# Queries read in PSUM, gate times root on GpSimd, and a moved table wait, in a fused attention and expert kernel

**Trace summary.** One profiled execution on the slowest core, in us unless ns is written; L12 is line 12 of the kernel. 1 busy time (PEld: TensorE's weight loads), 2 busy tenths in 40 slices (PEclk: granted clock), 3 DMA queues, 4 the chain that ended last, 5 costly groups with the idle time before them and its releaser, 6 DMA issues. The chain is left out here.

```text
span 527.4 us, 13035 instructions
## 1 busy us (share of the span) xinstructions
PE 472.0 (90%) x2879; PEld 346.0 (66%) x2880; DVE 395.0 (75%) x1301; ACT 363.8 (69%) x971; POOL 305.0 (58%) x287
## 2 busy tenths in 40 slices
PE   8798888888888887767999999999999999898892
PEld 2344444444444443467999999999999999795330
DVE  2999999999999999876677766666666645452775
ACT  4688888888888888554556665556665656453596
POOL 0005777777777777767765555555555664442740
PEclk9999999999999999788999999999999999999997
DMA  5555666666444443124332232222222222123994
GB/s 190 173 177 186 199 201 201 202 201 199 160 160 163 160 141 127 49 78 124 111 106 78 81 81 72 74 81 80 76 81 77 77 63 59 47 56 107 368 358 134
DMA packets 53848, 70.60 MB, mean 134 GB/s; under 512 B 8346, under 2 KB 32029, under 8 KB 53808
## 3 DMA queue, kind: packets, MB, share of 16 engines
q1 hardware_dynamic: 45392, 53.17, 32.8%
q0 software_dynamic: 8416, 16.99, 9.7%
HBM read 43.56 MB, written 27.03 MB: 134 GB/s over the span
## 5 line engine op out<-in xcount | busy, mean ns | idle before, releaser
L483 POOL DMA_INDIRECT expert_rows<-yres,slot x128 | 152.7, 1193 | 94.2 <-issue 79.3
L501 POOL DMA_INDIRECT expert_out<-yo,fdst x135 | 134.9, 999 | 98.0 <-ACT yo L688 70.3
L918 PE MATMUL ps<-w2s,kv 128*128 x1080 | 135.9, 278 | 0.3 <-issue 0.2
L918 PEld LDWEIGHTS ps<-w2s,kv 128*128 128x128 f32 x1080 | 128.5, 193 | 2.0 <-issue 1.4
L688 ACT ACTIVATE yo<-ps,fw 128x128 f32<-128x128 f32 x135 | 43.4, 364 | 84.4 <-PE ps L918 79.6
L903 PE MATMUL ps<-xb,state_r 128*128 128x256 f32 x672 | 93.4, 288 | 1.0 <-issue 1.0
L675 ACT ACTIVATE kv<-ps 128x512 f32<-128x512 f32 (+1 forms) x158 | 84.9, 539 | 11.5 <-PE ps L899 4.8
L903 PEld LDWEIGHTS ps<-xb,state_r 128*128 128x128 f32 x672 | 83.4, 189 | 1.3 <-issue 1.3
L749 PE MATMUL ps<-xs,wx 128*128 128x512 f32 x160 | 77.6, 601 | 0.9 <-DVE eps L989 0.5
L1009 DVE TENSOR_TENSOR_SCAN state<-dec,kv 128x512 f32<-128x512 f32 x64 | 75.0, 1208 | 0.1
L785 PE MATMUL ps<-state,others_c 128*128 128x512 f32 x128 | 67.7, 634 | 4.9 <-DVE state L1019 2.7
(11 more groups left out here) (143 smaller groups left out, 685.8 us busy)
## 6 DMA issues: line engine op xcount, KB each, us to landing
kv<-values SPq DMA_DIRECT2D x64, 256.0 KB, 3.6
xl<-expert_rows SPq DMA_DIRECT2D x56, 131.0 KB
xs<-x SPq DMA_DIRECT2D x16, 256.0 KB, 4.2
values<-vs SPq DMA_DIRECT2D x16, 256.0 KB, 2.0
state<-expert_out SPq DMA_DIRECT2D x16, 256.0 KB, 4.1
w1s<-expert_out SPq DMA_DIRECT2D x16, 256.0 KB, 4.9
out<-yres SPq DMA_DIRECT2D x16, 256.0 KB, 3.6
expert_out<-yo,fdst POOLq DMA_INDIRECT x135
```

Source lines behind the costliest of these rows:

```text
L483: pool.indirect_dma_start(out=rows, out_offset=bass.IndirectOffsetOnAxis(ap=slot[:, s % 2, m:m + 1], axis=0), in_=yres[:, s * TL + t, :], ...
L501: pool.indirect_dma_start(out=ybuf, out_offset=bass.IndirectOffsetOnAxis(ap=fdst[:, s.of(RB), t:t + 1], axis=0), in_=yo[:, s.of(RB), t, :] ...
L918: mm = nc.tensor.matmul(ps[:, 5 + s.par, t * P:(t + 1) * P], hb[:, s.par, f, t * P:(t + 1) * P], w2s[:, bass.ds(e, 1), f, :].rearrange("p ...
```

**Old kernel.**

| What | Value |
|---|---|
| time, median of three runs | 528.54 us (527.97 to 532.54) |
| the profiled execution: time, span | 529.19 us, 527.4 us |
| busy over the span: TensorE, VectorE, ScalarE, GpSimd | 472.0, 395.0, 363.8, 305.0 us |
| busy from 30 to 230 us, most of the attention: TensorE, VectorE, ScalarE, GpSimd | 171.73, 192.17, 167.01, 138.56 us |
| busy from 260 to 440 us, the experts: TensorE, VectorE, ScalarE, GpSimd | 180.00, 116.77, 109.73, 106.53 us |
| mean of one scan, 128 x 512, VectorE | 1208 ns |
| mean of gate times root, of gate times heads (one operand in PSUM), VectorE | 682 ns, 678 ns |

**Reference program.**

```
q, k, kg, v = x @ Wq, x @ Wk * SCALE, x @ Wg1 @ Wg2, x @ Wv      # 16 heads, 4 keys, 8 values each
gate = silu(x @ Wg + bg)
g = exp(log_sigmoid(kg) / 16)
state = state * g[..., None] + k[..., None] * v[..., None, :]     # for each token in turn
o = einsum('bhd,bhde->bhe', q, state)
o = (o - mean(o)) * rsqrt(var(o) + EPS)                           # for each head
x = layernorm(x + (gate * o) @ Wo)
logits = x @ gate_w.T
w, sel = top_k(logits, 2); w = softmax(w)
y = sum over the two of w * (silu(x @ w1[sel]) @ w2[sel])
x = layernorm(x + y)
```

**Patch.** TensorE projects the queries of the next unit at the end of a unit instead of near its start, and VectorE's products read them in PSUM; ScalarE's copy of them to SBUF is gone. The product of gate and root goes from VectorE to GpSimd, for all units but the last, and GpSimd makes the one of unit s-1 behind the scatters of unit s-3. The order of VectorE's work in a unit is new: scans and products stand between the other steps. TensorE waits for the fourth count of the table's semaphore ahead of its tile 7 instead of tile 3 (RB is 4).

```diff
 GpSimd
-            for s in range(UNITS - 1):
-                scatter(s)
-            scatter(UNITS - 1, (0, 1))
+            def gate_root(s):
+
+                pool.wait_ge(hrs_sb, s + 1)
+                pool.wait_ge(gate_sb, s + 1)
+                nc.gpsimd.tensor_tensor(gate[:, s % 2], gate[:, s % 2], hrs[:], ALU.mult).then_inc(hgate_sb, 1)
+
+            for s in range(1, UNITS):
+                if s >= 3:
+                    scatter(s - 3)
+                gate_root(s - 1)
+            for s in range(UNITS - 3, UNITS - 1):
+                scatter(s)
+            scatter(UNITS - 1, range(4))
 ScalarE
-            def copy_q(s, k):
-                if has(k, 0, UNITS):
-                    act.wait_ge(q_ps, s.n + 1)
-                    wait(act, qst_sb, (s.n - 1) * G)
-                    nc.scalar.activation(qs[:, s.par], qbank, ACT.Copy).then_inc(q_sb, 1)
...
-                copy_q(s + 1, kn)
 TensorE
             def queries(s, k):
                 if has(k, 0, UNITS):
-                    wait(pe, q_sb, s.n)
+                    wait(pe, qst_sb, s.n * G)
                     project(s, qbank, WQ, q_ps)
...
                 variances(s - 1, k1)
-                queries(s + 1, kn)
                 keys(s + 1, kn)
...
                 heads(s, k, 3)
+                queries(s + 1, kn)
...
-                if k == RB - 1:
+                if k == 2 * RB - 1:
                     pe.wait_ge(table_sb, 4)
...
-            steps(pe, 2, RB, FULL - 1, FULL + RB - 1 - (FULL - 1) % RB - 1, RB, bodyb)
+            steps(pe, 2, 2 * RB, FULL - 1, FULL + RB - 1 - (FULL - 1) % RB - 1, RB, bodyb)
 VectorE
                 if g == 0:
-                    dve.wait_ge(q_sb, s.n + 1)
+                    dve.wait_ge(q_ps, s.n + 1)
                 dve.wait_ge(scan_sb, s.n * G + g + 1)
-                v.tensor_tensor(state[:, s.par, g], qs[:, s.par], state[:, s.par, g], ALU.mult).then_inc(qst_sb, 1)
-
-            def head_gate(s, k):
-
-                if has(k, 0, UNITS):
-                    dve.wait_ge(hrs_sb, s.n + 1)
-                    dve.wait_ge(gate_sb, s.n + 1)
-                    v.tensor_tensor(gate[:, s.par], gate[:, s.par], hrs[:], ALU.mult).then_inc(hgate_sb, 1)
+                v.tensor_tensor(state[:, s.par, g], qbank, state[:, s.par, g], ALU.mult).then_inc(qst_sb, 1)
...
                 one_hots(s - 2, k2)
+                scan(s, k, 0)
+                row_diff(s - 2, k2)
+                masks(s - 2, k2)
                 keys_values(s, k, 2)
-                row_diff(s - 2, k2)
+                scan(s, k, 1)
+                product(s, k, 0)
+                mask_sums(s - 2, k2)
+                product(s, k, 1)
+                slot_terms(s - 2, k2)
                 keys_values(s, k, 3)
-                masks(s - 2, k2)
-                scan(s, k, 0)
-                scan(s, k, 1)
-                scan(s, k, 2)
-                mask_sums(s - 2, k2)
-                slot_terms(s - 2, k2)
-                head_gate(s - 1, k1)
                 slots(s - 2, k2)
                 apply_gate(s - 1, k1)
-                product(s, k, 0)
-                product(s, k, 1)
+                scan(s, k, 2)
                 scan(s, k, 3)
```

More of the change, by code:

```diff
@@ L212, in build @@
         ks = sb("ks", [P, 2, UNIT])
-        qs = sb("qs", [P, 2, UNIT])
         soft = sb("soft", [P, UNIT])
@@ L295, in build @@
         k_ps, d_ps, q_ps, z_ps, v_ps = (sem(s) for s in ("k_ps", "d_ps", "q_ps", "z_ps", "v_ps"))
-        k_sb, q_sb, v_sb = sem("k_sb"), sem("q_sb"), sem("v_sb")
+        k_sb, v_sb = sem("k_sb"), sem("v_sb")
         v_out, v_in = sem("v_out"), [[sem(f"v_in{u}{g}") for g in range(G)] for u in range(2)]
@@ L470, in _, with scatter @@
             nc.gpsimd.iota(dest_i[:], [[1, TT]], base=TOKENS // 2, channel_multiplier=TT).then_inc(setup_pool, 1)
-            def scatter(s, blocks=range(TL)):
+            def scatter(s, moves=range(TL * 2)):
                 pool.wait_ge(y_sb, (s + 1) * TL)
@@ L479, in scatter @@
                 settle(pool)
[L480 to L485, removed]
-            for s in range(UNITS - 1):
+                for m in moves:
+                    pool.indirect_dma_start(
+                        out=rows, out_offset=bass.IndirectOffsetOnAxis(ap=slot[:, s % 2, m:m + 1], axis=0),
+                        in_=yres[:, s * TL + m // 2, :], in_offset=None).then_inc(scattered[s % 2], 16)
+            def gate_root(s):
[7 more added lines that the diff above has]
+            for s in range(UNITS - 3, UNITS - 1):
                 scatter(s)
-            scatter(UNITS - 1, (0, 1))
+            scatter(UNITS - 1, range(4))
             def give_back(s, k):
                 if k in (TL - 1, TL):
-                    scatter(UNITS - 1, (k - 1,))
+                    scatter(UNITS - 1, (2 * k - 2, 2 * k - 1))
                 if not has(k, 2, TILES):
@@ L630, in row_fields @@
                                      ).then_inc(ef_sb, 1)
-            for stage in (copy_v, softplus_in, softplus_exp, softplus_ln, copy_k, decay_exp, copy_q):
+            for stage in (copy_v, softplus_in, softplus_exp, softplus_ln, copy_k, decay_exp):
                 stage(Step(0, 0, XB), 0)
@@ L1182, in _ @@
             v.tensor_copy(cnti[:], early_bank).then_inc(early_sb, 1)
-            head_gate(before, UNITS - 2)
             apply_gate(before, UNITS - 2)
```

**Predicted.** VectorE set the pace at 13.20 us a unit; with the gate product GpSimd would need about 13.7. Attention +6.5, first units -1, table wait -3 sum to +2.5: 531 us, 518 to 537 in 8 of 10 cases.

**After the run.** New time over old: 1.0252, so slower.

The changed kernel takes 543.2 us (542.73 to 544.42, four runs) against 528.83 us of the kernel before on the same chips (527.97 to 532.54, four runs). The ratio is 1.0252, with a 95% interval of 1.0218 to 1.0285: slower by 2.5%.

A forecast was written before the change was run, and what follows sets the result against it.

The forecast's parts named there:

- that of the attention: Attention units: from the third unit on some 0.5 us more each, thirteen times, +6.5 us; the first units give back 1.
- 0.8 us to spare in a unit: GpSimd in the attention: it idles 1.12 us for the slots, 0.8 us above the usual 0.30.
- 13.7 us with the gate product: GpSimd per attention unit: 12.08 us of scatters, 0.30 to start them and a 1.28 us product need about 13.7 us.
- wait about 1 us at the gate: VectorE in the attention: the gate waits behind eight GpSimd scatters, so VectorE would wait there about 1 us.
- The reads of queries in PSUM: VectorE's products in the attention: reading queries from PSUM should cost nothing; the gate's product out of PSUM took 0.68 us.
- The moved wait for the table: TensorE at the experts' start: its 2.61 us wait mostly goes and slower matmuls behind it may speed up, -3 us.
- The other side: Attention: spread-out scans slow scatters less, GpSimd fits 12.6 us, thirteen units gain 0.6 each, about 518 us; faster by over 1%: 0.31.

**Why the prediction was wrong.**

The prediction was slightly slower, 531 us, with 518 to 537 as its range; the kernel took 543.2 us. The direction was right, the size and one of the two causes were missed. The term that failed is that of the attention: the prediction added 0.5 us a unit, and the units measure 1.32 us more.

**The main cause.** The change made a unit of the attention 14.52 us long instead of 13.20, by two loops that meet. First, GpSimd multiplies gate and root between two units' scatters, and while it does, VectorE's keys-values product stands still (1.77 us instead of 0.68); the slots come behind that product, and the next scatters behind the slots. Second, TensorE projects the queries ahead of the next unit's values, so values, keys and positions come late, VectorE waits 0.68 us for the positions, and the keys-values product is pushed into the very time in which GpSimd multiplies. With the gate product alone put back on VectorE the kernel took 536.58 us, with the queries alone put behind the values 530.93 us, and with both 529.16 us against 529.53 us of the kernel before. In the new order of VectorE's work the queries' place was the larger lever, since it both costs a wait and brings about the collision; with the queries put right the gate product on GpSimd leaves 0.4% of loss. In the old order the gate product alone was enough for the whole loss: the kernel before with nothing but that product on GpSimd took 542.57 us. The late queries alone in the old order were not run.

**GpSimd was said to have 0.8 us to spare in a unit, and to need 13.7 us with the gate product. This step failed.** It was right that GpSimd becomes a bound, and the gate product took 1.28 us, as estimated. But the 1.12 us that GpSimd idled before its first scatter were not mostly spare. The slots ended at 122.20, and the scatter began at 123.13, so 0.93 us of the idle time was the way from the slots to a scatter, and only 0.19 us, from the end of the scatter before at 122.01, was room. GpSimd's timeline of the kernel before has the scatter that ended at 122.01:

```profile
120.08 1.93 POOL L483 DMA_INDIRECT expert_rows<-yres,slot  x1 [0.30 <-issue]
```

The sum took 0.30 us for the start. The scatters on the other hand became shorter, 11.52 us for eight instead of 12.08. The two errors nearly cancel (0.63 more, 0.56 less), and the miss of 0.8 us a unit (14.44 instead of 13.7) is the next point.

**VectorE was expected to wait about 1 us at the gate. This step failed: it lost the time elsewhere.** The gate's user did not wait in the steady units of the changed kernel. VectorE lost 1.09 us in its keys-values product and 0.68 us before the slot terms, 1.77 us in all against the 0.60 us it was spared. The loss at the keys-values product also lengthens GpSimd's loop, by 0.57 us for the rest of that product and 0.12 for the slots. With the slots put ahead of that product, and nothing else changed, the kernel took 534.2 us. GpSimd's product ran from 127.95 to 129.23, and the keys-values product from 128.03 to 129.80. In the next unit it started later, at 143.62, and still ended 0.56 us after GpSimd's (144.52 and 143.96). The prediction's sum took each engine's work as if it ran alone and had no term for this. The Trainium skill, "SBUF — State Buffer", section "Who interferes with whom", says that "A DVE instruction with two SBUF inputs contends with a GpSimd instruction that reads SBUF"; its section "Summary: rules for kernel authors" says that the second of the two to issue fully blocks until the first has finished. The trace agrees: the product that started second ended 0.57 and 0.56 us after GpSimd's, and it takes 0.68 us where nothing is in its way.

**The order of TensorE was not weighed at all. This step is missing.** The sum has no term for the queries' new place. It lengthens the way from a unit's last product to the next unit's positions: ScalarE's copy of the values began 2.83 us after the start of that product in the kernel before (127.00 to 129.83) and 3.69 us in the changed one (120.19 to 123.88). With the gate product back on VectorE and the queries behind the values ScalarE waited 2.3 us for the values in 11 units, in the changed kernel 10.7 us in 10.

**The reads of queries in PSUM were said to cost nothing. Right:** 672 ns each, 676 before.

**The moved wait for the table was said to give 3 us. Right in kind, but in the changed kernel another loss took it back:** the 2.61 us wait is gone, but TensorE then waited 1.7 us for VectorE's rows of the next tiles, and its first 24 products took 5.46 us instead of 3.07, at a granted clock of 0.50, the lower of TensorE's two levels, to which it fell after TensorE had waited 3.07 us for VectorE. Tile 7 began 27.36 us after the first product, 27.35 before. In the two kernels with the moved wait whose first products took 3.07 and 3.08 us, that with the gate product and the queries put back and that with the gate product alone put back, it began after 24.87 and 25.05 us, so there the wait gave 2.3 to 2.5 us. From the first product to the end the changed kernel shows 293.65 us instead of 295.28; that gain of 1.6 came behind tile 7, and its cause is open.

**The other side,** that GpSimd fits into 12.6 us if the scatters are slowed less, was half seen in one run. In the changed kernel the eight scatters took 11.52 us instead of 12.08. With the queries behind the values every second unit took 12.59 us, but the one after it about 15.0: VectorE waited 1.19 us in it for the gate and 0.73 us for the positions.

**What to carry to other kernels.**

Before work goes to an engine that looks idle, split its idle time into room and start time: the end of the releasing instruction against the start of the released one tells which it is. Then ask what the two engines share, and where in the other's order the new instruction will fall: an instruction that is blocked passes its delay to all that stands behind it, here the one that releases the blocking engine. And a projection that moves by a few places on TensorE moves every chain that begins behind it, even if its own result is in time.

**What the runs showed of the hardware.**

GpSimd's product of two operands in SBUF stops VectorE's work that reads two operands in SBUF: a product of 0.68 us took 1.77, and three scans of 3.45 us took 4.52. A product of VectorE with one operand in PSUM beside the same GpSimd product took its usual 0.67 us (137.50 to 138.17, GpSimd's from 137.78 to 139.04, with the slots put ahead of the keys-values product).

GpSimd's scatter begins 0.93 us after the slots for which it was waiting (129.92 to 130.85; several waits stand before it in GpSimd's program). Where GpSimd comes late and the slots have long been there, it begins 0.17 us after the instruction before it: with the queries behind the values, at 137.68 behind a gate product that ended at 137.51.
